# Modulation columns by one-column matmuls, the condition inside the constants, four tiles' statistics first, and QKV tails of two tiles in two 32-row groups

## The chip, the cores and the metric

The kernel runs on the 8 cores of one Trainium2 chip. Each core executes the same program on its own data; the time is that of the slowest core, in device microseconds, and the median of 3 runs before was 161.55 us (159.81 to 162.32). Cores share no data. One execution was also taken by the profiler.

## The reference

Two conditioned transformer blocks over x of 2 x 512 tokens of 144 features, 16 heads of 9 features:

```python
mod = silu(c) @ ada_w + ada_b                      # c: 144 numbers per batch
sh_msa, sc_msa, g_msa, sh_mlp, sc_mlp, g_mlp = split(mod, 6)
h = layer_norm(x) * (1 + sc_msa) + sh_msa
x = x + g_msa * attention(h, wq, wk, wv, wo)       # softmax over 512 keys
h = layer_norm(x) * (1 + sc_mlp) + sh_mlp
x = x + g_mlp * (gelu(h @ fc1_w + fc1_b) @ fc2_w + fc2_b)
# second block: the same, with a mixture of 4 experts (top 2) as its MLP
```

What the change touches is how shift and scale of each of the four norms come about (four "modulations", each a product of silu(c), 144 numbers and a one, with a 145 x 288 matrix), how the normalised x gets its scale and shift, and the QKV projection.

## The kernel before

A core owns one tile of 128 tokens of one batch, but the first block is computed for all four tiles of the batch, since keys and values of the second need them; the own tile comes first. The 144 features are split into a main part of 128 and a tail of 16 plus a row of ones (17 rows). Everything is placed by hand: each engine has one list of instructions, in the order in which the code is written, and waits on semaphores. Nothing is reordered by a scheduler.

The stage around the change is the start, up to the attention of the first block. For two tiles at a time (`u` is 0 or 1): VectorE takes statistics (`stats`), GpSimd raises variance to the power -1/2 (`rstd_of`), VectorE normalises (`normalise`, writes `z`), TensorE transposes (`transpose_z`), ScalarE applies scale and shift to the main part (`modulate`, writes `hT`), VectorE to the tail (`tails`, writes `hR`), TensorE projects (`project`: main part, then tail, for q and k), ScalarE copies q and k out (`qk_out`). Then q and k are cut into three bf16 parts on VectorE (first tile's queries and first head group's keys) and GpSimd (`split_keys`, `split_queries`), transposed by TensorE (`queries`, `keys`), copied by VectorE or ScalarE into `qT` and `kT`, and multiplied: `for_max` (scores for the row maximum, taken by `row_max`), `less_max` (scores with the maximum subtracted), `exponential` on ScalarE, `group_outputs` (probabilities times values). `values` and `gate_row` are interleaved between the first of these.

`columns(n)` on VectorE makes the shift and scale columns of norm n: four products of a transposed weight matrix `ada_c` with a broadcast row `silu_row`, each summed by its accumulator. `modulation(n)` makes the scale `ab_a` and offset `ab_b` of them. For n = 1 the columns stand between the key split and the copies of the keys. TensorE also runs `keep_warm`: matmuls of `warm`, 512 columns, whose result nobody reads.

Of the kernel before, what the change touches and what calls it, by code (L numbers as in the profile page):

```python
# [6 lines left out]
ALU = mybir.AluOpType  # L7
# [26 lines left out]
NMOD = 4  # L34
NG = 4 * D
# [28 lines left out]
CB_BANK = 3  # L64
# [41 lines left out]
def two_blocks(nc, x, cond, consts, ada_cols, ada_gates, wqkv, w_tails, w_parts, wo, wo_tails, w1, w2, b2, out):  # L106
    ctx = ExitStack()
    with ctx:
# [27 lines left out]
        w_tail = sb("w_tail", [P, NWT])  # L136
# [3 lines left out]
        ada_c = sb("ada_c", [P, 4 * NMOD, D + 1])  # L140
# [8 lines left out]
        NC_ = (P, 8, 8, E, 4)  # L149
        cst = sb("cst", [P, sum(NC_)])  # L150
        idf, ln_w, ln_b, gate_m, less = [cst[:, sum(NC_[:n]):sum(NC_[:n + 1])] for n in range(5)]
# [4 lines left out]
        c_row = sb("c_row", [P, D])  # L156
        silu_row = sb("silu_row", [P, D + 1])
        cols = sb("cols", [P, 4, 2, 2])
# [26 lines left out]
        NAMES = """x_in0 x_in1 cond_in consts_in ada0_in ada1_in ada2_in adag_in wq_in wt0_in wt1_in wf_in wt2_in w1_in w2_in  # L185
        wo_in we_in w2e_in out_done
        wt_pad hr_pad ones_p z_pad vs_pad qk_pad ones_o ones_h w_split h_split half_set table id_b silu_a one_v warm_v cb_tr cb_v cols_v mod_v gate_mm
# [37 lines left out]
        def _(sp):  # L225
            sp.dma_start(X[:, 0:TU, :], x[0:SU, :].rearrange("(c p) d -> p c d", p=P)).then_inc(s["x_in0"], 16)
            sp.dma_start(ada_c[:, 0:NMOD, :], ada_cols[:, 0:NMOD, :]).then_inc(s["ada0_in"], 16)
            sp.dma_start(cst[:, :], consts).then_inc(s["consts_in"], 16)
            sp.dma_start(X[:, TU:T, :], x[SU:S, :].rearrange("(c p) d -> p c d", p=P)).then_inc(s["x_in1"], 16)
            sp.dma_start(wq_m[:, :, :], wqkv.rearrange("l p f -> p l f")).then_inc(s["wq_in"], 16)  # L230
            sp.wait_ge(s["wt_pad"], 1)
            sp.dma_start(w_tail[0:RG, 0:3 * D], w_tails[:, 0:3 * D]).then_inc(s["wt0_in"], 16)
            sp.dma_start(ada_c[:, NMOD:2 * NMOD, :], ada_cols[:, NMOD:2 * NMOD, :]).then_inc(s["ada1_in"], 16)
            sp.dma_start(ada_g[:, :], ada_gates[0:P, :]).then_inc(s["adag_in"], 16)
            sp.dma_start(ada_gt[:, :], ada_gates[P:D + 1, :]).then_inc(s["adag_in"], 16)
            sp.dma_start(ada_c[:, 2 * NMOD:, :], ada_cols[:, 2 * NMOD:, :]).then_inc(s["ada2_in"], 16)
            sp.dma_start(w_tail[0:RG, 3 * D:], w_tails[:, 3 * D:]).then_inc(s["wt1_in"], 16)
            sp.dma_start(w_rest[:, 0:W_GATE], w_parts[:, 0:W_GATE]).then_inc(s["wf_in"], 16)
            sp.dma_start(wo_m[:, :, :], wo.rearrange("l p f -> p l f")).then_inc(s["wo_in"], 16)
            sp.dma_start(wo_t[:, :, :], wo_tails.rearrange("l p f -> p l f")).then_inc(s["wo_in"], 16)  # L240
            sp.dma_start(w1_m[:, 0:HID], w1[:, 0:HID]).then_inc(s["w1_in"], 16)
# [12 lines left out]
        def _(pool):  # L254
# [52 lines left out]
            pool.memset(w_tail[:, :], 0.0).then_inc(s["wt_pad"], 1)  # L307
            pool.memset(z[:, :, D:P + RP], 0.0).then_inc(s["z_pad"], 1)
            pool.memset(hR[:, :, :], 0.0).then_inc(s["hr_pad"], 1)
# [8 lines left out]
            rstd_of(0, 1)  # L318
            pool.wait_ge(ln[0]["y"], 2)
            pool.memset(hm0_last[R0:R0 + RG], 1.0).then_inc(s["ones_h"], 1)  # L320
# [20 lines left out]
            max_parts(0, 4)  # L341
            pool.wait_ge(s["wo_in"], 32)
# [42 lines left out]
        def _(act):  # L385
            act.dma_start(c_row[:, :], cond.partition_broadcast(P)).then_inc(s["cond_in"], 16)
# [8 lines left out]
            def modulate(n, u):  # L395
                w = P * len(tiles_of(n, u))
                act.wait_ge(s["mod_v"], 3 * (n + 1))
# [69 lines left out]
            act.wait_ge(s["cond_in"], 16)  # L467
            act.activation(silu_row[:, 0:D], c_row[:, :], ACT.Silu).then_inc(s["silu_a"], 1)
            preload(ACT.Exp, 2)
            act.wait_ge(s["consts_in"], 16)  # L470
            copy(idb[:, :], idf[:, :], s["id_b"])

            for u in range(U):
# [888 lines left out]
```

## Time and profile before

| | us |
|---|---|
| median of 3 runs | 161.55 (159.81 to 162.32) |
| the profiled execution, device time | 161.49 |
| its span on the slowest core (core 7) | 159.9 |
| what lies around the span | 1.6 |
| spans of the other cores | 154.7 to 159.2 |
| busy on core 7: TensorE, VectorE, ScalarE, GpSimd | 135.6, 100.2, 78.3, 67.9 |

The span runs from the first to the last instruction of a core. Busy time of TensorE includes the matmuls that only keep it busy. Cores differ in when their first transfer landed and in the granted TensorE clock of a few stretches.

### The profile page before, as it was taken

What the parts mean: (1) busy time and instruction counts of PE and PEld (TensorE: products, weight loads), DVE (VectorE), ACT (ScalarE), POOL (GpSimd) and SP (SyncE); (2) the same over time, 40 slices, a digit from 0 to 9 for tenths busy, and PEclk for the clock granted to TensorE, in tenths of its full rate; (3) what the DMA queues carried; (4) which work ended last, traced back from release to release, by engine and by line L of the source; (5) the groups of instructions that cost most, each with busy time, mean ns of one, the idle gap of its engine ahead of it and who ended that gap; (6) DMA issues with size and microseconds to landing.
All of it is one profiled execution on the core that took longest, in us unless ns stands there. A gap on an engine that the chain in (4) does not pass through costs nothing.

```text
span 159.9 us, 4585 instructions; the slowest of 8 cores (154.7 to 159.9 us)
## 1 busy us (share of the span) xinstructions
PE 135.6 (85%) x1562; PEld 84.8 (53%) x1562; DVE 100.2 (63%) x255; ACT 78.3 (49%) x114; POOL 67.9 (42%) x153
## 2 busy tenths in 40 slices
PE   5977968978999999798899789989773699578993
PEld 2324634754556565454566557674640256335982
DVE  0038686667766987897894628855869960145551
ACT  3041443359677685955678621182490556801420
POOL 7313146575586777777647104011001139801200
PEclk9999995599999999999999999999999557999999
DMA  4797659938500000000000000000000000000000
GB/s 43 116 246 246 147 112 233 168 115 187 227 0 4 4 0 4 6 2 4 0 4 4 0 0 0 4 4 0 0 0 4 0 0 4 0 0 2 4 0 18
DMA packets 5836, 7.65 MB, mean 48 GB/s; under 512 B 311, under 2 KB 4698, under 8 KB 5585
## 3 DMA queue, kind: packets, MB, share of 16 engines
q1 hardware_dynamic: 5671, 7.30, 18.5%
q10 hardware_dynamic: 144, 0.07, 1.1%
q8 instruction: 13, 0.21, 0.6%
q14 instruction: 8, 0.07, 0.1%
HBM read 7.29 MB, written 0.07 MB: 46 GB/s over the span
## 4 chain that ended last, share of the span: by engine, by line
PE 48%; DVE 15%; issue 11%; POOL 10%; ACT 6%; DMA 6%; DVEq 1%; POOLq 0%; ACTq 0%
PE ps L1038 9%; DMA X<-in_x 6%; PE ps L981 5%; DVE mx L652 5%; PE ps L963 5%; PE ps L1288 3%; PE ps L1258 3%; POOL wR L266 2%; ACT kT L393 2%; ACT prob L446 2%; PE ps L1174 2%; POOL wR L268 2%; POOL w_rest L268 2%; PE ps L828 2%; PE ps L870 2%
## 5 line engine op out<-in xcount | busy, mean ns | idle before, releaser
L652 DVE TENSOR_REDUCE mx<-ps 128x2 f32<-128x1024 f32 x40 | 48.4, 1221 | 10.9 <-PE ps L963 10.2
L446 ACT ACTIVATE prob<-ps 128x1024 f32<-128x1024 f32 x40 | 40.3, 1024 | 16.4 <-PE ps L981 15.4
L1038 PE MATMUL ps<-prob,vS 128*32 128x128 f32 x640 | 26.7, 289 | 0.0
L828 PE MATMUL ps<-warm 128*128 128x512 bf16 x69 | 19.9, 428 | 1.6 <-DVE warm L674 1.6
L963 PE MATMUL ps<-kT,qT 54*128 54x512 bf16 x80 | 17.2, 421 | 4.3 <-ACT prob L446 1.7
L1038 PEld LDWEIGHTS ps<-prob,vS 128*32 128x32 f32 x640 | 15.8, 113 | 8.1 <-issue 6.7
L981 PE MATMUL ps<-qmT,kT 56*128 56x128 bf16 x320 | 17.8, 231 | 1.8 <-DVE qmT L657 1.8
L259 POOL TENSOR_TENSOR rstd<-ve,minus_half 128x2 f32<-128x2 f32 (+1 forms) x7 | 4.9, 697 | 32.8 <-DVE ve L572 32.8
L283 POOL CAST qk<-mx 128x4 bf16<-128x4 f32 x20 | 4.0, 201 | 28.2 <-DVE mx L652 26.9
L981 PEld LDWEIGHTS ps<-qmT,kT 56*128 56x128 bf16 x320 | 10.3, 99 | 10.5 <-issue 10.0
L828 PEld LDWEIGHTS ps<-warm 128*128 128x128 bf16 x69 | 7.2, 108 | 9.5 <-issue 5.4
L266 POOL TENSOR_SCALAR wR<-w_rest,cst 102x288 bf16<-102x288 f32 (+1 forms) x20 | 10.2, 511 | 2.2 <-POOL w_rest L268 2.0
L399 ACT ACTIVATE hT<-ps,ab_b,ab_a 128x256 f32<-128x256 f32 (+1 forms) x7 | 3.8, 549 | 12.9 <-PE ps L836 10.3
L393 ACT ACTIVATE kT<-ps 128x1024 bf16<-128x1024 bf16 x7 | 6.9, 1039 | 6.1 <-PE ps L922 6.1
L657 DVE COPY qmT<-ps 128x256 bf16<-128x256 bf16 x20 | 5.7, 284 | 6.5 <-PE ps L1019 6.5
L563 DVE BATCH_NORM_STATS2 st<-X 128x6 f32<-128x144 f32 x13 | 3.7, 304 | 9.5 <-DMA X<-in_x 8.8
L963 PEld LDWEIGHTS ps<-kT,qT 54*128 54x128 bf16 x80 | 4.5, 97 | 8.3 <-issue 7.4
L298 POOL TENSOR_TENSOR w<-w,gates 128x288 f32<-128x288 f32 (+1 forms) x12 | 8.8, 776 | 0.0
L1019 PE MATMUL ps<-idb,qk 128*128 128x128 bf16 x40 | 5.9, 231 | 2.5 <-POOL qk L285 2.5
L268 POOL TENSOR_TENSOR wR<-w_rest,wR 102x288 bf16<-102x288 f32 (+1 forms) x10 | 7.4, 735 | 1.5
L268 POOL TENSOR_TENSOR w_rest<-w_rest,wR 102x288 f32<-102x288 f32 (+1 forms) x10 | 7.3, 733 | 1.5
L393 ACT ACTIVATE qT<-ps 128x512 bf16<-128x512 bf16 (+1 forms) x7 | 5.4, 777 | 4.8 <-PE ps L883 2.1
(149 smaller groups left out, 224.6 us busy)
## 6 DMA issues: line engine op xcount, KB each, us to landing
w<-in_w SPq DMA_DIRECT2D x1, 1296.0 KB, 17.3
w_m<-in_w SPq DMA_DIRECT2D x1, 1152.0 KB, 9.1
w_rest<-in_w_parts SPq DMA_DIRECT2D x1, 919.6 KB
ada_c<-in_ada_cols SPq DMA_DIRECT2D x2, 290.0 KB, 8.8
ada_c<-in_ada_cols SPq DMA_DIRECT2D x1, 580.0 KB, 9.7
wq_m<-in_wqkv SPq DMA_DIRECT2D x1, 432.0 KB, 8.6
X<-in_x SPq DMA_DIRECT2D x2, 144.0 KB, 9.4
ada_g<-in_ada_gates SPq DMA_DIRECT2D x1, 288.0 KB
```

What stands on the lines that cost most here:

```text
L266: pool.tensor_scalar(part, rest, less[0:RP, 2 + n:3 + n], 1.0, ALU.mult, ALU.mult).then_inc(s["w_split"], 1)
L268: pool.tensor_tensor(part if n else rest, rest, part, ALU.subtract).then_inc(s["w_split"], 1)
L298: pool.tensor_tensor(to, to, by, ALU.mult).then_inc(s["gated"], 1)
L393: act.activation(out_, in_, ACT.Copy).then_inc(sem_, 1)
L446: act.activation(prob[:, g % PROBS, 2 * pp:2 * pp + 2, :, :], ps[:, b:b + 2, :].rearrange("p b (c q) -> p b c q", c=T), ACT.Exp, scale=1.0 ...
L652: v.reduce_max(mx[:, j % 2, 2 * n:2 * n + 2], ps[:, b:b + 2, :], AX.X, negate=True).then_inc(q["mx"], 1)
L657: v.tensor_copy(qmT[:, g % 2, :, :].rearrange("p n s -> p (n s)"), psb[other_bank(l, 2 * g + 3)][:, 0:2 * P]).then_inc(q["qm_ev"], 1)
L828: mm(ps[:, bank, :], warm[:, 0:P], warm[:, :], start=True, stop=True)
L963: last = mm(ps[:, b + hh, :], qT[rows, j % 2, n, :], kT[rows, n, :], start=True, stop=True)
L981: last = mm(ps[:, b + hh, c * P:(c + 1) * P], kT[rows, k % NPAIR, c * P:(c + 1) * P], qmT[rows, g % 2, pp, :], start=True, stop=True)
L1019: last = pe.transpose(psb[other_bank(l, 2 * g + 3)][:, pp * P:(pp + 1) * P], qk[:, 0, j, 4 * m + 2 * pp:4 * m + 2 * pp + 2, :], idb[:, :])
L1038: last = mm(ps[RG * h:RG * (h + 1), bank, c0:c0 + P], vS[:, m, c, h, :], prob[:, g % PROBS, h, c, :], start=(c == 0), stop=(c == T - 1), t ...
```

## The change

- The host no longer sends transposed weights for the modulation. `ada_b` and `ada_bt` hold the weights with the 144 (plus one) condition features on partitions, and `columns` moves to TensorE: per norm and per column (main and tail of shift and scale) a matmul over 128 rows and one over 17 rows, with the weights as stationary operand and one moving column, `silu_c`. Norm 0 has 8 such matmuls in bank 0, right after the 30 warm matmuls and ahead of the first transposes. The other three norms have 24 together, after `queries(0, 0)` and ahead of `keys(0)`; three of four warm matmuls there go. Three more go ahead of `project(0, 1)`, with two transposes of `silu_row`.
- VectorE loses all `columns` and the modulations of norms 1 to 3. ScalarE copies the 12 columns, GpSimd works out all three modulations in four small instructions after `max_parts(0, 4)`. The broadcast of silu(c) for the gate rows moves from TensorE and ScalarE to two copies on GpSimd.
- The condition comes as two columns of the constants, which ScalarE's queue fetches. x arrives in a layout that gives each partition one run of 1152 B for two tiles rather than two of 576 B, and its second half is fetched second. The second block's QKV weights are fetched later.
- VectorE takes the statistics of all four tiles before it normalises.
- The tails of two tiles stand on partitions 0 to 31 and 32 to 63 (scale, offset and tail weights are there twice), so each tail product of the QKV projection and of the values uses 32 rows in place of 128. The zero filling of `w_tail` and `hR` goes.

```diff
+            def columns(norms, bank):
+
+                pe.wait_ge(s["silu_a"], 2)
+                pe.wait_ge(s["ada1_in" if norms[0] else "ada0_in"], 32)
+                for i, n in enumerate(norms):
+                    for m in range(NMOD):
+                        lo, w = (m // 2 * 2 * P + m % 2 * (P, RP)[m // 2], (P, RP)[m // 2])
+                        to = ps[0:w, bank, i * NMOD + m:i * NMOD + m + 1]
+                        mm(to, ada_b[:, n, lo:lo + w], silu_c[:, 0:1], start=True, stop=False, skip_group_check=True)
+                        last = mm(to, ada_bt[:, n, lo:lo + w], silu_c[0:KT_, 1:2], start=False, stop=True, skip_group_check=True)
+                    last.then_inc(s["cols_mm"], 1)
...
             queries(0, 0, 0, NPAIR, 7)
-            keep_warm(4, 4)
+            columns((1, 2, 3), CB_BANK)
+            keep_warm(4, 1)
             keys(0)
```
```diff
+            def modulations():
+
+                shift, scale = cols[:, :, :, 0], cols[:, :, :, 1]
+                pool.wait_ge(s["cols_a"], 1)
+                pool.tensor_scalar(one_plus[:, :, :], scale, 1.0, None, ALU.add).then_inc(s["mod_p"], 1)
+                pool.wait_ge(s["mod_p"], 1)
+                pool.tensor_tensor(ab_a[:, 1:], one_plus[:, :, :], ln_w[:, 1:], ALU.mult).then_inc(s["mod_p"], 1)
+                pool.tensor_tensor(ab_p[:, 1:], one_plus[:, :, :], ln_b[:, 1:], ALU.mult).then_inc(s["mod_p"], 1)
+                pool.wait_ge(s["mod_p"], 3)
+                pool.tensor_tensor(ab_b[:, 1:], ab_p[:, 1:], shift, ALU.add).then_inc(s["mod_p"], 1)
```
```diff
-                    mm(ps[:, QKV_BANK[l][t], k0:c1], hR[:, u, (t % TU) * P:(t % TU + 1) * P],
-                       w_tail[:, W_QKV[l] + k0:W_QKV[l] + c1], start=False, stop=True).then_inc(s["qkv_mm"], 1)
+                    rows = slice(RG * (t % TU), RG * (t % TU + 1))
+                    mm(ps[:, QKV_BANK[l][t], k0:c1], hR[rows, u, (t % TU) * P:(t % TU + 1) * P],
+                       w_tail[rows, W_QKV[l] + k0:W_QKV[l] + c1], start=False, stop=True).then_inc(s["qkv_mm"], 1)
```
```diff
             stats(0, 0)
-            v.wait_ge(s["silu_a"], 1)
-            v.wait_ge(s["one_v"], 1)
-            columns(0)
+            stats(0, 1)
             normalise(0, 0)
-            v.wait_ge(s["consts_in"], 16)
-            modulation(0)
-            stats(0, 1)
-            v.wait_ge(s["hr_pad"], 1)
+            modulation()
+            normalise(0, 1)
             tails(0, 0)
-            normalise(0, 1)
             tails(0, 1)
```

In TensorE's list, from the second tail projection (L858) to the second group of keys, stood before (`qk` are query or key parts, `warm` the idle matmuls, `kT,qT` is `for_max`):

```order
L858 MATMUL ps<-w_tail,hR 128x288 x2
L903 MATMUL ps<-idb,qk 128x128 x8
L828 MATMUL ps<-warm 128x512 x4
L922 MATMUL ps<-idb,qk 128x128 x8
L828 MATMUL ps<-warm 128x512 x2
L963 MATMUL ps<-kT,qT 128x512 x2
```

In the changed kernel the same place begins as follows; the last four of these rows end the first norm's group, and its like follows twice more:

```order
L867 MATMUL ps<-w_tail,hR 128x288 x2
L924 MATMUL ps<-idb,qk 128x128 x8
L905 MATMUL ps<-silu_c,ada_b 128x1
L906 MATMUL ps<-silu_c,ada_bt 128x1
L905 MATMUL ps<-silu_c,ada_b 128x1
L906 MATMUL ps<-silu_c,ada_bt 128x1
L905 MATMUL ps<-silu_c,ada_b 102x1
L906 MATMUL ps<-silu_c,ada_bt 102x1
```

and it ends so:

```order
L905 MATMUL ps<-silu_c,ada_b 102x1
L906 MATMUL ps<-silu_c,ada_bt 102x1
L836 MATMUL ps<-warm 128x512
L943 MATMUL ps<-idb,qk 128x128 x8
L836 MATMUL ps<-warm 128x512 x2
L984 MATMUL ps<-kT,qT 128x512 x2
```

24 one-column matmuls now stand ahead of the keys' transposes (L922, now L943) in place of three warm ones.

On VectorE, the end of the key split, the first keys' copies and the first row maxima stood before as

```order
L219 TENSOR_TENSOR qk<-sp_v,qk 128x2x4x9
L631 SCALAR_TENSOR_TENSOR ada_c,cols<-ada_c,silu_row 128x145 x4
L699 COPY kT<-ps 128x512 x2
L638 SCALAR_TENSOR_TENSOR ab_a<-cols,cst 128x2
L639 SCALAR_TENSOR_TENSOR ab_p<-cols,cst 128x2
L641 TENSOR_TENSOR ab_b<-ab_p,cols 128x2
L652 TENSOR_REDUCE mx<-ps 128x2 x4
```

and stand now as

```order
L219 CAST qk<-sp_v 128x2x4x18
L221 TENSOR_TENSOR qk<-sp_v,qk 128x2x4x9
L712 COPY kT<-ps 128x512 x2
L671 TENSOR_REDUCE mx<-ps 128x2 x4
L676 COPY qmT<-ps 128x256
```

The columns and the modulation of norm 1 are gone from between the split, the copies and the maxima.

## Rows read from the trace of the kernel before

**Rows 1.** Spans and mean granted clock of three cores.
```profile
core 0: 155.9 us, clock 0.967
core 1: 157.6 us, clock 0.957
core 7: 159.9 us, clock 0.947
```

**Rows 2.** Core 7, chain that ended last, 0 to 45 us: start, us, what.
```profile
1.07 9.06 DMA X<-in_x
...
22.03 0.44 POOL qk L211
...
24.71 1.01 PE ps L922 x8
...
35.99 0.26 ACT gates L393
...
40.74 0.57 PE ps L1038 x16
```

**Rows 3.** Core 7, TensorE 0 to 30 us: start, us, operation [idle before <-releaser].
```profile
1.61 9.49 PE L828 MATMUL ps<-warm 128*128 128x512 bf16 x30 [1.61 <-DVE warm L674]
12.95 0.30 PE L836 MATMUL ps<-cst,z 128*128 128x128 f32 x1 [1.85 <-DVE z L587]
...
19.87 0.61 PE L903 MATMUL ps<-idb,qk 128*128 128x128 bf16 x8
20.32 1.03 PE L828 MATMUL ps<-warm 128*128 128x512 bf16 x4
22.15 0.61 PE L922 MATMUL ps<-idb,qk 128*128 128x128 bf16 x8 [0.81 <-DVE qk L219]
...
23.82 0.39 PE L963 MATMUL ps<-kT,qT 54*128 54x512 bf16 x2 [0.63 <-DVE kT L699]
24.71 1.01 PE L922 MATMUL ps<-idb,qk 128*128 128x128 bf16 x8 [0.50 <-POOL qk L219]
```

**Rows 4.** Core 7, VectorE 9 to 30 us.
```profile
10.23 0.52 DVE L563 BATCH_NORM_STATS2 st<-X 128x6 f32<-128x144 f32 x2 [8.76 <-DMA X<-in_x]
...
11.40 0.31 DVE L631 SCALAR_TENSOR_TENSOR ada_c<-ada_c,silu_row 128x145 f32<-128x145 f32 x1
...
12.45 0.62 DVE L587 TENSOR_SCALAR z<-X,mv,rstd 128x144 f32<-128x144 f32 x2
...
23.26 0.74 DVE L699 COPY kT<-ps 128x512 bf16<-128x512 bf16 x2
```

**Rows 5.** Core 7, ScalarE before 24 us.
```profile
16.22 0.90 ACT L393 ACTIVATE qk<-ps 128x288 f32<-128x288 f32 x2 [1.93 <-PE ps L858]
...
17.15 0.56 ACT L399 ACTIVATE hT<-ps,ab_b,ab_a 128x256 f32<-128x256 f32 x1
```

**Rows 6.** Core 7, TensorE at 146 us: four-column matmuls with 128x128 weights.
```profile
146.39 0.36 PE L1269 MATMUL ps<-cst,hT 128*128 128x4 f32 x2
146.61 1.58 PE L1258 MATMUL ps<-hT,w_m 128*128 128x128 f32 x12
```

**Rows 7.** Core 1, TensorE, then ScalarE: the stretch of rows 2 and 3.
```profile
22.96 0.39 PE L963 MATMUL ps<-kT,qT 54*128 54x512 bf16 x2 [0.62 <-DVE kT L699]
23.86 0.61 PE L922 MATMUL ps<-idb,qk 128*128 128x128 bf16 x8 [0.50 <-POOL qk L219]
...
33.29 0.28 ACT L393 ACTIVATE gates<-ps 128x144 f32<-128x144 f32 x1
```

**Rows 8.** Core 7 by stretches: us, then busy of PE, PEld, DVE, ACT, POOL, PEclk, DMA.
```profile
20.00:24.00 4.00, 2.56 (x25) 1.31 (x22) 3.45 (x19) 1.68 (x5) 1.69 (x4) 1.00 0.53 112
24.00:28.00 4.00, 3.50 (x18) 1.97 (x17) 2.73 (x6) 1.32 (x2) 2.61 (x7) 0.56 1.03 233
28.00:32.00 4.00, 3.95 (x24) 2.92 (x22) 2.47 (x3) 1.45 (x3) 2.09 (x6) 0.59 0.90 167
```

**Rows 9.** Core 0, the same view.
```profile
24.00:28.00 4.00, 3.05 (x26) 1.96 (x24) 3.34 (x4) 1.92 (x5) 2.94 (x10) 1.00 1.08 185
```

**Rows 10.** Core 7, GpSimd, then TensorE, 43 to 54 us.
```profile
47.29 0.20 POOL L283 CAST qk<-mx 128x4 bf16<-128x4 f32 x1 [0.55 <-DVE mx L652]
50.77 0.28 PE L1019 MATMUL ps<-idb,qk 128*128 128x128 bf16 x2
```

**Rows 11.** Core 7, around the columns of norms 2 and 3 (chain, then VectorE).
```profile
98.90 0.65 PE ps L828 x3
120.05 3.49 DVE L652 TENSOR_REDUCE mx<-ps 128x2 f32<-128x1024 f32 x3 [1.14 <-PE ps L963]
```

More of the change, by code:

```diff
@@ L34 @@
 NMOD = 4
+AW = 2 * (P + NPART * (DT + 1))
 NG = 4 * D
@@ L148, in two_blocks @@
         gates = sb("gates", [P, 4, D])
-        NC_ = (P, 8, 8, E, 4)
+        NC_ = (P, 8, 8, E, 4, 2)
         cst = sb("cst", [P, sum(NC_)])
-        idf, ln_w, ln_b, gate_m, less = [cst[:, sum(NC_[:n]):sum(NC_[:n + 1])] for n in range(5)]
+        idf, ln_w, ln_b, gate_m, less, c_col = [cst[:, sum(NC_[:n]):sum(NC_[:n + 1])] for n in range(6)]
         ln_w = ln_w.rearrange("p (n k) -> p n k", n=4)
@@ L695, in _ @@
                 split(v, q["spv"], NSPLIT_Q + u * NSPLIT_K, 1, slice(u * TU, (u + 1) * TU), heads_of(0), sp_v)
-            columns(1)
             for n in range(2):
@@ L743, in _ @@
             variance_eps(1, 1)
-            columns(2)
             normalise(1, 1)
             normalise_parts(1, 1)
-            modulation(2)
             modulated_parts(1, 1)
@@ L765, in _ @@
                 split(v, q["spv"], NSPLIT_Q + u * NSPLIT_K, 1, slice(u * TU, (u + 1) * TU), slice(0, NH), sp_v)
-            columns(3)
-            modulation(3)
             for i in range(NU[1]):
@@ L1307, in filled, with twice @@
         return np.concatenate([w, np.zeros((rows - len(w),) + w.shape[1:], np.float32)])
+    def twice(w, under):
+        return np.concatenate([filled(tail(w, under, 1), RG)] * 2)
     ada_wb = [np.concatenate([f[L0 + "ada_w"], f[L0 + "ada_b"][None]]), np.concatenate([f[L1 + "w_adaln"], f[L1 + "b_adaln"][None]])]
-    ada_cols = []
-    for w in ada_wb:
-        for lo in (0, 3):
-            parts = [w[:, m * D:(m + 1) * D].T for m in (lo, lo + 1)]
-            ada_cols += [c[0:P] for c in parts] + [filled(tail(c, np.zeros((1, D + 1), np.float32))) for c in parts]
+    ada_all = np.zeros((D + 1, 4, AW), np.float32)
+    for n in range(4):
+        for m in range(2):
+            w = ada_wb[n // 2][:, (n % 2 * 3 + m) * D:(n % 2 * 3 + m + 1) * D].T
+            under = np.zeros((1, D + 1), np.float32)
+            t = tail(w, under) if n in PART_NORMS else twice(w, under)
+            ada_all[:, n, m * P:(m + 1) * P] = w[0:P].T
+            ada_all[:, n, 2 * P + m * RP:2 * P + m * RP + len(t)] = t.T
     ada_gates = np.concatenate([w[:, m * D:(m + 1) * D] for w in ada_wb for m in (2, 5)], axis=1)
@@ L1345, in _lay_out @@
         tiles = f["x"][b].reshape(T, P, D)
-        cores.append({**shared, "x": np.concatenate([tiles[own:], tiles[:own]]).reshape(S, D), "cond": f["cond_1152"][b:b + 1]})
+        c = f["cond_1152"][b]
+        cores.append({**shared, "x": np.concatenate([tiles[own:], tiles[:own]]).transpose(1, 0, 2),
+                      "consts": np.concatenate([consts, c[0:P, None], filled(c[P:D, None])], axis=1)})
     return cores
```

140 lines of the change are left out of this document (75 added, 65 removed).

## The prediction

> **What bounds the kernel now.** I read four views in this order. The spans of the cores first [rows 1]: core 7 sets the time, and core 1 ends 2.3 us, core 0 4.0 us ahead of it, so a cost that falls on the early cores alone is partly free. Then the chain that ended last [rows 2]: the start is bound by x (9.06 us from issue to landing), after which the work goes from engine to engine without slack until the key split. There the chain passes through GpSimd's split of the second head group's keys, which TensorE waits for, and from 24.71 us through TensorE and ScalarE to the first gate row at 35.99 us. Then each engine's own list in that stretch: TensorE has only 4 warm matmuls between the queries' transposes (to 20.48) and the keys' (22.15, of which 0.81 us is plain waiting) [rows 3], and VectorE copies the keys at 23.26 although they were transposed at 22.76, because the columns of norm 1 stand in between [rows 4]. Last the stretches with their granted clock: core 7 ran at about half clock from 24 to 32 us [rows 8], core 0 at full clock [rows 9]. Core 1 took 9.43 us from the second group of keys to the gate row (23.86 to 33.29) [rows 7], core 7 11.28 (24.71 to 35.99) [rows 2]; so half clock over that stretch costs 1.85 us.
>
> The change takes work off VectorE and puts it on TensorE, and the question is what it costs there.
>
> **The price of a one-column matmul.** No row has one. The nearest are the two passes of the four-column logits matmul: they start at 146.39, and the next instruction with the same weight size starts at 146.61, so 0.11 us per pass with 128 columns of weights [rows 6]; the moving side, four columns, explains none of it. An fp32 matmul is two passes. With 102 weight columns I take 0.11 x 102/128 = 0.088. From below, the row for 16 passes with 32 weight columns each in 0.57 us, 0.036 a pass [rows 2], though each of those loads a quarter as much. From above, 0.22 should the loads halve their pace at half clock. I take 0.11 and 0.088, since the shape is that of rows 6. The matmuls over 17 rows have as many weight columns as those over 128; no row prices a short one apart.
>
> The Trainium skill (TensorE: Matmul & The Clock Gate, LDWEIGHTS) says the load's time goes by the columns and not by the rows, so that a 32x128 load costs as much as a 128x128 one. By that rule the 17-row matmuls cost the full price; without it they might be at the lower bound, and the sum below would be some 1.5 us less.
>
> **The block of 24.** 48 passes: 24 x 0.11 + 24 x 0.088 = 4.75 us, starting at 20.45 on core 7 where the queries' transposes end. It ends at 25.2. One warm matmul (0.21), then the keys' transposes, 0.61, to 26.05; VectorE is free now and copies at once, the first half in 0.41, so `for_max` of the first pair starts at about 26.6 rather than 23.82, and the second group of keys at 27.0 rather than 24.71 (the 0.50 us that TensorE waited for GpSimd is absorbed). That is **+2.3 us** at full clock. The gap that was there before (1.67 us from 20.48 to 22.15) is already counted, and so is what VectorE saves (0.5 us at the copies). From here TensorE and ScalarE carry the chain, GpSimd's slack does not help, and I find no later stage that would give it back: in the middle the cycle of maxima, GpSimd, TensorE runs with waits on both sides, so all of it moves by the same amount.
>
> **The clock behind the block.** On core 7 the clock fell behind a stretch in which TensorE was busy 2.56 of 4 us [rows 8]. The block is a longer stretch of matmuls that are almost nothing but weight loads. I expect the clock to fall on every core at its end, and to come back after the dense work that follows. On core 7: the block's last 0.7 us becomes 1.4, the warm matmul and the keys go from 0.82 to about 1.45 (the eight transposes took 1.01 at half clock, 0.61 at full, in rows 3), so +1.3 with rounding; what follows then costs 1.2 of the full 1.85, as less of it is left; and 1.85 was paid already. Core 7: 2.3 + 1.3 + 1.2 - 1.85 = **+2.95**. Core 1, at full clock before: 2.3 + 1.3 + 1.2 = +4.8, which takes it to 162.4 before the start is counted. Core 0 gets the same and stays below.
>
> **The start.** The first norm's 8 matmuls are 16 passes, 8 x 0.11 + 8 x 0.088 = 1.6 us. They begin when the 30 warm matmuls end, 11.10 on core 7 [rows 3], if their weights have landed, and end at 12.7. z before was ready from 12.45 on with its columns (four at 0.25) in front; now a second set of statistics, 1.2 us from 10.23 to 11.40 by the first [rows 4], stands there: 12.6. So core 7 starts its first transposes at about 13.05 instead of 12.95, **+0.1 to 0.2**. On the early cores the 1.6 us is in full on the path, since there the warm matmuls end last: core 1 +0.5, core 0 +1.6. What comes after is bound by ScalarE: it copies q and k of two tiles without a pause from 16.22 to 17.12 and then applies the scale at 17.15 [rows 5]. So the earlier z of the third and fourth tile, the two transposes and the three warm matmuls removed from ahead of `project(0, 1)`, and a second tail product that overlaps the first in another row group are all worth nothing: the first tail of each pair ends when it did. From below, x could land up to 0.5 us earlier with half as many pieces and the weights behind it; from above 0.5 late if the new weights land after 11.6.
>
> **The rest at nothing.** GpSimd's four small instructions, by L283 0.20 us each and some 0.1 more for each wait, are about 1.2 us in front of `max_parts(0, 5)`, which had 0.55 idle [rows 10]. It is 0.65 late, but its result is used by TensorE's L1019 at 50.77 only, 2.9 us after it was done. The two broadcast copies fall into time in which GpSimd waits for the key split. On VectorE columns and modulation of norm 2 lie beside TensorE's second-layer products: z is ready while TensorE still runs its warm matmuls to 99.55 [rows 11]. Those of norm 3 end at 118.9 and the first maximum waits another 1.14 us for its scores [rows 11]. So what VectorE loses there is worth 0, at most 0.1. The later fetch of the second block's weights has some 80 us.
>
> The 32-row tail products switch the array's tiling. In the chain the switch between L1038 (column groups), L981 (row halves) and full matmuls shows no gap, so I price it at 0. The Trainium skill (TensorEngine Tiling (Array Packing), Key Properties) says that changing the tiling mode drains the engine. By that, four switches in the first projections and eight around the four `values` would each wait for the pipe, an estimate of at most 0.1 us, or about 1 us more in all; the sum leaves it out.
>
> **The sum.** Core 7: 159.9 + 2.95 + 0.15 = 163.0. Core 1: 157.6 + 4.8 + 0.5 = 162.9. With 1.6 us around the span, **164.6 us**, 3.1 above the profiled execution's 161.49, which stands at the median (161.55).
>
> **The rivals.**
> - *The clock stays.* If the block keeps the clock at full, core 7 even gets back what it lost: 2.3 - 1.85 + 0.15 = +0.6, and core 1 at +2.8 is then 160.4, core 7 160.5. Time **162.1**. For it: core 0 kept full clock in the stretch in which core 7 lost it [rows 9]. Against: that core's warm matmuls stood there, and three of those four are gone now.
> - *The passes are cheap.* At 0.036 a pass the block is 1.7 us, which fits into the gap before 22.15. Then VectorE's saved 0.5 us is up against GpSimd's key split (TensorE waits for it to 24.71), so nothing is gained there, but the clock may stay up on core 7: **159.7 to 161.5**. Rows 6 speak against it.
> - *Slower by clearly more than 2%.* The one mechanism is the clock at half for a second stretch: the block slows itself from its middle (2.4 us doubled, +1.7 over my 0.7) and the work behind pays the full 1.85 rather than 1.2. From about 1.5 us of block at half clock on this decides. Core 1 then gets +7.1: 165.2, time **166.8**.
> - *Faster than 158.3.* It needs the cheap passes, full clock on core 7 (-1.85) and x a microsecond earlier at once.
>
> **How the numbers follow.** Clock falls at the block's end, 164.6 within about 1 either way: 0.50. Clock stays, 162.1: 0.25. Cheap passes: 0.10. Longer half clock, 166.8: 0.12. Faster: 0.03. A change of 2% (3.2 us) is about what a measurement of this kernel can tell from none; the bound above is 164.8. The forecast's half splits almost evenly over it (0.27 within, 0.23 above), the next two lie within (0.34 with a little for faster), the last above. Faster 0.04, within 2% 0.60, slower 0.36. The range reaches from 161.0 (rival one, less the start's lower bound) to 166.5.
>
> **What would show it.** In the changed profile: the 16 passes of the first group and the 48 of the second, with 1.6 and 4.75 us or more from first to last start; TensorE's wait ahead of the keys' transposes gone; the keys' copies on VectorE right behind them; granted clock below 1 in the stretch after the block on cores 0 to 4 too; ScalarE's first gate copy at about 39 us on core 7 instead of 35.99, and all stages behind it as long as before. A block under 3 us, or the clock at full behind it, makes the forecast too high; a stage after 60 us that got shorter would be a gain that I have missed.

## The result and the profile after

The changed kernel takes 178.19 us (176.03 to 178.31), the kernel before 161.55 (159.81 to 162.32) beside it: a ratio of 1.1045, with an interval of 1.0978 to 1.1112. The forecast of 164.6 and its range are missed by far: +16.6 us instead of +3. Four of the kernels in the table below have no ratio, because in most of their executions the cores of one die ran at a lower granted clock than those of the other; every time is the median over all executions of its kernel.

The cores of the profiled execution fall into two groups, where before they lay between 154.7 and 159.9 [rows 1]:

```profile
core 0: 174.2 us, clock 0.860
core 1: 168.9 us, clock 0.919
core 2: 166.5 us, clock 0.918
core 3: 168.5 us, clock 0.919
core 4: 176.1 us, clock 0.855
core 5: 166.6 us, clock 0.918
core 6: 174.1 us, clock 0.863
core 7: 168.4 us, clock 0.919
```

So two things are to be explained: some 8.5 to 12 us that every core lost, and 6 to 8 more on cores 0, 4 and 6, which set the time.

What every core lost is seen on core 7. TensorE, start and duration in us, as in rows 3:

```profile
10.56 0.28 PE L905 MATMUL ps<-silu_c,ada_b 128*128 128x1 f32 x2
...
12.76 0.33 PE L844 MATMUL ps<-cst,z 128*128 128x128 f32 x1
...
14.72 2.13 PE L861 MATMUL ps<-wq_m,hT 128*128 128x288 f32 x4
...
21.26 0.33 PE L905 MATMUL ps<-silu_c,ada_b 128*128 128x1 f32 x2
21.52 0.38 PE L906 MATMUL ps<-silu_c,ada_bt 17*128 17x1 f32 x2
21.83 0.38 PE L905 MATMUL ps<-silu_c,ada_b 128*128 128x1 f32 x2
...
28.14 0.59 PE L905 MATMUL ps<-silu_c,ada_b 128*128 128x1 f32 x2
28.66 0.58 PE L906 MATMUL ps<-silu_c,ada_bt 17*128 17x1 f32 x2
...
30.90 0.61 PE L836 MATMUL ps<-warm 128*128 128x512 bf16 x1
```

Read the starts, not the durations. The group of 8 runs from 10.56 to 12.76, 2.2 us where 1.6 was forecast, and the four 288-column products behind it take 2.13 us at half clock. In the kernel before, core 7 ran them at full clock:

```profile
14.43 1.21 PE L853 MATMUL ps<-wq_m,hT 128*128 128x288 f32 x4
```

The block of 24 runs from 21.26 to 30.90: 9.64 us where 4.75 was forecast. A matmul of two passes starts 0.31 us before the next at full clock (21.52 to 21.83) and 0.52 at half (28.14 to 28.66).

Where the 0.31 us goes is seen in the weight loads (PEld). Core 2, full clock, each load by itself:

```profile
10.25 0.19 PEld L905 LDWEIGHTS ps<-silu_c,ada_b 128*128 128x128 f32 x1
10.36 0.19 PEld L905 LDWEIGHTS ps<-silu_c,ada_b 128*128 128x128 f32 x1
10.56 0.18 PEld L906 LDWEIGHTS ps<-silu_c,ada_bt 17*128 17x128 f32 x1
10.67 0.18 PEld L906 LDWEIGHTS ps<-silu_c,ada_bt 17*128 17x128 f32 x1
```

The second load of a matmul starts 0.11 us after the first, over 128 rows and over 17. From the last load over 128 rows to the first over 17 it is 0.20 us, and the same on the way back. So each change of the number of rows costs some 0.09 us.

VectorE and ScalarE of core 7, the rows that answer to rows 4 and the first gate of rows 2:

```profile
4.82 0.52 DVE L585 BATCH_NORM_STATS2 st<-X 128x6 f32<-128x144 f32 x2 [3.35 <-DMA X<-in_x]
...
6.92 0.62 DVE L609 TENSOR_SCALAR z<-X,mv,rstd 128x144 f32<-128x144 f32 x2
...
32.47 0.76 DVE L712 COPY kT<-ps 128x512 bf16<-128x512 bf16 x2 [9.44 <-PE ps L943]
```
```profile
43.66 0.29 ACT L412 ACTIVATE gates<-ps 128x144 f32<-128x144 f32 x1
```

x is there 5.4 us earlier than before (4.82 against 10.23), and z at 6.92 instead of 12.45, but TensorE is at its warm matmuls and the group until 12.76, where its first transposes started at 12.95 before; next to nothing comes of it. VectorE waits 9.44 us for the keys, and the first gate is 7.7 us later than in rows 2 (43.66 against 35.99); the span of this core grew by 8.5.

What cores 0, 4 and 6 lost on top is in the granted clock. Core 4, then core 2, by stretches (columns as in rows 8):

```profile
24.00:28.00 4.00, 4.00 (x18) 3.88 (x18) 0.00 (x0) 0.00 (x0) 3.06 (x9) 0.50 1.14 222
...
48.00:52.00 4.00, 4.00 (x43) 2.35 (x46) 1.91 (x3) 2.87 (x5) 0.88 (x2) 0.50 0.03 6
...
56.00:60.00 4.00, 4.00 (x52) 1.81 (x45) 1.52 (x2) 1.89 (x2) 0.75 (x4) 0.50 0.00 0
```
```profile
28.00:32.00 4.00, 3.67 (x23) 2.43 (x24) 1.30 (x3) 0.18 (x1) 0.00 (x0) 0.50 1.04 182
32.00:36.00 4.00, 3.55 (x26) 2.01 (x24) 3.44 (x4) 2.53 (x4) 1.49 (x6) 0.96 0.43 114
```

On core 2 the clock is at 1.2 GHz until 32.3 us (from 22.0) and then back; on core 4 from 23.3 to 60.8, 37.5 us on end, with TensorE busy for 3.67 to 4.00 us of every 4. Cores 0 and 6 have 30.7 us of it. Before, the longest such stretch in this part was 6.8 us.

The two groups of cores differ in one thing. On the five good cores the clock was back (at 32.2 to 34.5 us) before the first 32-row product of `values` started (33.0 to 35.5). On cores 0, 4 and 6 it was still at half when that product started at 36.0, and all four of them began at half clock.

### The profile page after: what moved, and what is told of

The parts are those of the page before. It is cut to its first block, busy times and chain, and to the rows that moved or that the text cites. A ratio compares the mean times of both kernels' runs of the same rounds, so it can differ in the third digit from the quotient of the medians.

```text
span 176.1 us, 4654 instructions; the slowest of 8 cores (166.5 to 176.1 us)
## 1 busy us (share of the span) xinstructions
PE 155.1 (88%) x1613; PEld 98.9 (56%) x1618; DVE 95.3 (54%) x214; ACT 77.9 (44%) x114; POOL 67.9 (39%) x157
## 4 chain that ended last, share of the span: by engine, by line
PE 69%; DVE 10%; issue 8%; POOL 7%; ACT 3%; DVEq 0%; POOLq 0%; ACTq 0%
PE ps L1059 9%; PE ps L836 7%; PE ps L1002 6%; PE ps L984 6%; DVE mx L671 4%; PE ps L906 3%; PE ps L905 3%; PE ps L1311 3%; PE ps L1196 2%; PE ps L1176 2%; PE ps L1281 2%; PE ps L861 2%; POOL wR L270 2%; PE ps L943 2%; PE ps L1040 2%
## 5 line engine op out<-in xcount | busy, mean ns | idle before, releaser
L1059 PE MATMUL ps<-prob,vS 128*32 128x128 f32 x640 | 27.9, 299 | 0.0
L984 PE MATMUL ps<-kT,qT 54*128 54x512 bf16 x80 | 19.0, 467 | 3.0 <-DVE mx L671 1.0
L1059 PEld LDWEIGHTS ps<-prob,vS 128*32 128x32 f32 x640 | 16.5, 116 | 8.9 <-issue 7.5
L1002 PE MATMUL ps<-qmT,kT 56*128 56x128 bf16 x320 | 18.9, 242 | 1.8 <-DVE qmT L676 1.7
L836 PE MATMUL ps<-warm 128*128 128x512 bf16 x58 | 17.6, 448 | 2.0 <-DVE warm L693 1.6
L1002 PEld LDWEIGHTS ps<-qmT,kT 56*128 56x128 bf16 x320 | 10.9, 103 | 11.3 <-issue 11.2
L836 PEld LDWEIGHTS ps<-warm 128*128 128x128 bf16 x63 | 6.7, 111 | 9.4 <-issue 5.8
L676 DVE COPY qmT<-ps 128x256 bf16<-128x256 bf16 x20 | 5.7, 286 | 10.1 <-PE ps L1040 10.0
L1040 PE MATMUL ps<-idb,qk 128*128 128x128 bf16 x40 | 6.4, 249 | 2.7 <-POOL qk L289 2.6
L213 POOL CAST qk<-qk 128x288 bf16<-128x288 f32 (+1 forms) x6 | 3.0, 505 | 14.4 <-DVE qk L221 14.2
```

The source lines that it names most:

```text
L676: v.tensor_copy(qmT[:, g % 2, :, :].rearrange("p n s -> p (n s)"), psb[other_bank(l, 2 * g + 3)][:, 0:2 * P]).then_inc(q["qm_ev"], 1)
L836: mm(ps[:, bank, :], warm[:, 0:P], warm[:, :], start=True, stop=True)
L984: last = mm(ps[:, b + hh, :], qT[rows, j % 2, n, :], kT[rows, n, :], start=True, stop=True)
L1002: last = mm(ps[:, b + hh, c * P:(c + 1) * P], kT[rows, k % NPAIR, c * P:(c + 1) * P], qmT[rows, g % 2, pp, :], start=True, stop=True)
L1040: last = pe.transpose(psb[other_bank(l, 2 * g + 3)][:, pp * P:(pp + 1) * P], qk[:, 0, j, 4 * m + 2 * pp:4 * m + 2 * pp + 2, :], idb[:, :])
L1059: last = mm(ps[RG * h:RG * (h + 1), bank, c0:c0 + P], vS[:, m, c, h, :], prob[:, g % PROBS, h, c, :], start=(c == 0), stop=(c == T - 1), t ...
```

## The experiments

Each kernel changes the kernel before or the one after. They were timed in four batches, and the kernel before took 160.71, 160.56, 160.24 and 160.60 us in them. "Against before" is the ratio to the kernel before in the same batch, with its 95% interval. "Core spans" are those of all cores in all executions, lowest, median and highest. "Fed" means that warm matmuls or repeated products stand between the others.

| kernel | us | against before | core spans |
|---|---|---|---|
| before (52 executions) | 160.2 to 160.7 | | 154.1, 156.8, 160.8 |
| after | 178.19 | 1.1045 (1.0978 to 1.1112) | 166.1, 168.8, 176.3 |
| before + block | 166.99 | 1.0376 (1.0283 to 1.0469) | 161.1, 163.8, 166.2 |
| before + block, fed | 169.41 | 1.0532 (1.0474 to 1.0590) | 163.2, 165.8, 168.2 |
| before + group of 8 | 161.79 | 1.0075 (1.0048 to 1.0103) | 156.5, 159.0, 160.1 |
| before + 32-row tails | 167.53 (166.08 to 169.68) | | 154.8, 160.8, 168.1 |
| of these in the projections only | 160.59 | 1.0011 (0.9969 to 1.0052) | 154.3, 156.9, 160.9 |
| of these in the values only | 168.28 (167.10 to 170.60) | | 155.3, 160.8, 169.1 |
| values over rows 0 to 31 | 169.06 (164.44 to 170.47) | | 155.2, 158.8, 168.9 |
| the added wait only | 160.18 | 0.9976 (0.9932 to 1.0021) | 154.0, 157.0, 159.5 |
| values only, fed | 167.05 | 1.0401 (1.0284 to 1.0518) | 155.5, 157.9, 165.7 |
| after, tails over 128 rows | 170.96 | 1.0661 (1.0550 to 1.0771) | 164.8, 166.7, 172.6 |
| after without the block | 168.34 | 1.0418 (1.0253 to 1.0583) | 156.9, 160.9, 169.4 |
| after without one-column matmuls | 165.42 (157.78 to 167.15) | | 154.3, 155.6, 165.2 |
| before + layout of x | 159.58 | 0.9928 (0.9893 to 0.9962) | 154.0, 156.6, 158.9 |
| before + condition in rows | 158.55 | 0.9839 (0.9761 to 0.9918) | 154.3, 155.6, 157.8 |
| early | 157.70 | 0.9831 (0.9756 to 0.9905) | 152.3, 154.2, 156.7 |

In the kernels without a ratio the low clock lies on single cores of both dies, on others each time, and it goes with one edit. In all 52 executions of the kernel before no core had a mean clock under 0.925, and none of the 20 with the projections' tails alone or the added wait alone did. In each of the 22 executions of the kernel before with 32-row values (all tails, values only, rows 0 to 31, fed) one to six of the eight cores were under 0.92.

### First: the block, the rest, and the transfers

**The block alone**, on the kernel before:

```diff
             queries(0, 0, 0, NPAIR, 7)
-            keep_warm(4, 4)
+            block(4)              # 24 matmuls of one column, over 128 and 17 rows by turns
+            keep_warm(4, 1)
             keys(0)
```

> The kernel before with nothing but a stand-in for the block: 24 fp32 matmuls of one moving column (the same weight shapes, taken from the QKV weights, result unread) in place of three of the four warm matmuls ahead of the keys' transposes; VectorE keeps its columns. If the block alone makes the change slow, by its passes of 0.155 us at full and 0.26 at half clock and by the clock that falls in it, this kernel takes 170 to 176 us. If the start (the first group of 8, x earlier, the 32-row tails) is what costs, it stays under 165 us.

166.99 us. The forecast had +2.3 for the block and some 2.5 for the clock behind it on an undisturbed core; it costs 6.3 in the kernel and 7.0 on the median core. Core 5, TensorE, from the first pass to the warm matmul behind the last:

```profile
19.71 0.33 PE L1096 MATMUL ps<-silu_row,wq_m 128*128 128x1 f32 x2
...
28.27 0.61 PE L828 MATMUL ps<-warm 128*128 128x512 bf16 x1
```

8.56 us, with the clock falling inside the block at 23.9. At 0.155 and 0.133 a pass (128 and 102 weight columns, the change of rows included) it would be 6.9 at full clock. The time lies between the two theories: the block costs 6 of 16 us and is not all.

**After without the block**:

```diff
-            act.wait_ge(s["cols_mm"], 4)
+            act.wait_ge(s["cols_mm"], 1)
...
-            columns((1, 2, 3), CB_BANK)
-            keep_warm(4, 1)
+            pe.wait_ge(s["ada1_in"], 32)
+            keep_warm(4, 4)
```

> The changed kernel without the block of 24: norms 1 to 3 take their scale and shift from whatever the warm matmuls left in that bank, so their modulation is left out of the computation; four warm matmuls stand there as before. If the block is the cause of all of the loss, the time comes back to 161 us or less; as x now lands 2 to 6 us earlier, 157 to 161. If the first group and the 32-row tails cost something too, 163 to 168.

168.34 us, just above the second range: some 9 to 10 us go with the block, and 7.6 over the kernel before are left. Core 6 kept its clock until 120 us and had a span of 156.9; core 0, at 167.0, was at half clock from 12.2 to 15.6 and again from 46.4 to 56.6. So what is left is not the same on all cores. A part of core 0's span is something else: from 138.5 to 165.8 us it had a granted clock of 0.81, as cores 1 to 3 had late in this execution.

**The two changes of transfers**:

```diff
-    sp.dma_start(X[:, 0:TU, :], x[0:SU, :].rearrange("(c p) d -> p c d", p=P)) ...
+    sp.dma_start(X[:, 0:TU, :], x[:, 0:TU, :]) ...           # layout of x
...
-    act.dma_start(c_row[:, :], cond.partition_broadcast(P)) ...
+    act.dma_start(c_row[:, :], cond) ...                     # 128 equal rows
```

> The kernel before with only the host layout of x changed (one run of 1152 B per partition for two tiles). If the number of pieces made x late, x lands at about 4 us on all cores, and the slowest core gains up to 3 us: 158 to 160. If the fetch of the condition that reads one HBM row for all partitions is what held the queues back, x still lands at 6 to 10 us and the time is 161 to 162.

> The kernel before with only the condition's fetch changed: the host sends 128 copies of the row, and each partition reads its own. If 128 reads of one HBM row were what held the queues back, x lands at about 4 us here and the time is 158 to 160. If it was the number of pieces of x, nothing moves: 161 to 162.

159.58 and 158.55 us. Each gains a little, the condition's more. With the layout x landed at 6.3 to 8.0 us, so its latest landing came 2.1 us earlier; with the condition as 128 rows it landed at 3.9 to 4.4 on all cores, where before it was 6.0 to 10.1. VectorE of core 7 in that kernel, against 10.23 in rows 4:

```profile
4.33 0.52 DVE L563 BATCH_NORM_STATS2 st<-X 128x6 f32<-128x144 f32 x2 [2.87 <-DMA X<-in_x]
```

### Second: the group, the tails, and a fed block

**After without any one-column matmul**: as above, and `columns((0,), COL_BANK)` gone too.

> The changed kernel without any of its 64 one-column passes: neither the group of 8 behind the warm matmuls nor the block of 24 (four warm matmuls stand in the block's place). The modulation columns of all four norms are left out, VectorE and GpSimd work on constant columns; everything else of the change stays (layout of x, condition in the constants, statistics first, 32-row tails, the three warm matmuls gone). Theory A: the group of 8 alone makes the rest of the change slow, by its 2.4 us and by the half clock of 3.4 us behind it; then this kernel falls back to 157.5 to 160. Theory B: the 32-row tails and the missing warm matmuls cost the clock by themselves; then it stays at 164 to 168, near the 168.3 of the kernel without the block, with stretches of half clock at 12 to 17 us as there.

165.42 us, theory B in the time, with a picture that neither theory had: the median core needs 155.6, less than before's 156.8, but in the profiled execution three cores (160.3 to 163.4) sit at half clock from 24 us on for 17.1, 17.1 and 23.9 us. The group cannot be the cause of those. It is also a matter of luck whether a core is struck: in one execution of five none was (lowest mean clock 0.956), and that one took 157.78 us.

**The group alone** behind the 30 warm matmuls of the kernel before:

> The kernel before with 16 one-column passes behind its 30 warm matmuls, their results unused; nothing is left out. They take 2.3 to 2.5 us at full clock. z is ready at about 12.5 us there, so 0 to 1.5 us of it lies beside the wait for x. Theory A (the group costs its time and then the clock): half clock for about 3.4 us from 12 to 17 us on several cores, and 162.5 to 164.5 us. Theory B (the group costs only its time): full clock, and 160.5 to 162.

161.79 us, 1.2 more (2.2 on the median core). Core 3, TensorE; it answers to the stretch after 12.95 in rows 3:

```profile
10.87 0.28 PE L891 MATMUL ps<-warm 128*128 128x1 f32 x2
...
13.07 0.33 PE L836 MATMUL ps<-cst,z 128*128 128x128 f32 x1
...
14.73 2.13 PE L853 MATMUL ps<-wq_m,hT 128*128 128x288 f32 x4
```

2.2 us of group, then half clock for 3.4 us on five of eight cores: theory A in its mechanism, but the time lies in the range of theory B.

**The 32-row tails alone**: two copies of the tail weights, transposes of 64 columns, products over `rows`, and the wait of the first gate row for the values.

```diff
+    rows = slice(RG * (t % TU), RG * (t % TU + 1))
-    mm(to, hR[:, u, c:c + P], w_tail[:, ...
+    mm(to, hR[rows, u, c:c + P], w_tail[rows, ...
...
```

> The kernel before with the 32-row tails alone: two copies of the tail weights, transposes of 64 columns, the tail products of two tiles in two row groups, the last pass of the first gate row behind the four values. Nothing is left out. Theory A (the tails are worth nothing either way): 160 to 161.5, and the granted clock as before. Theory B (a 32-row product counts less towards the clock, and the switches of tiling drain the engine): half clock behind the projections or behind the values on most cores, 162.5 to 166.

167.53 us: above both ranges. The edit that was priced at nothing costs 7 us by itself, more than the block. It does so only on some cores: in the profiled execution core 0 took 165.3 with the clock at half from 25.7 us on for 27.3 us, core 1 took 154.8 and kept full clock through this part.

**The fed block**: a warm matmul behind each pair of the block's 24.

> The kernel before with the same block of 24 one-column matmuls as in the run with the block alone, and one warm matmul behind each of the 12 pairs of them... that is 12 warm matmuls more, about 2.6 us at full clock. Nothing is left out. Theory A (half clock makes a good part of the block's price): the clock stays at full, the block takes 7.2 + 2.6 = 9.8 us, hardly more than the 8.6 to 9.4 us that it took unfed, and nothing behind it is late: 164.5 to 167, no slower than the 167.0 of the block alone. Theory B (the block's own duration is all of it): the warm matmuls are added on top, 169 to 171.

169.41 us, theory B in the time. Feeding does not hold the clock: it fell on all eight cores, at 24.3 us on core 0, for 6.8 to 13.7 us as without feeding. Core 0 shows something else:

```profile
21.45 0.39 PE L828 MATMUL ps<-warm 128*128 128x512 bf16 x1
21.67 0.26 PE L1096 MATMUL ps<-silu_row,wq_m 128*102 128x1 f32 x2
21.86 0.33 PE L1097 MATMUL ps<-silu_row,wq_m 17*102 17x1 f32 x2
22.13 0.39 PE L828 MATMUL ps<-warm 128*128 128x512 bf16 x1
```

Behind a warm matmul the first two passes take 0.19 us, the next two 0.27. The first weight load is hidden under the 512 columns ahead of it; one-column passes have nothing to hide the next load under.

### Third: which tails

**The projections only, the values only.**

> The kernel before with the 32-row tail products in the projections alone; the four values products go over 128 rows, of which the rows from 32 on belong to the other tile or are zero, so their sums aren't the reference's. Theory A (the values in the attention's first part bring the long half clock): 160 to 162 us, no stretch of half clock over 7 us before 60 us. Theory B (the projections do): 165 to 168, and stretches of 10 us and more from about 24 us.

> The kernel before with the 32-row tail products in the four values products alone, with the last pass of the first gate row behind them; the projections' tails go over 128 rows, of which some belong to the other tile, so their sums aren't the reference's. Theory A (the values): 165 to 168 us, and stretches of half clock of 10 us and more from about 24 us on some cores. Theory B (the projections): 160 to 162.

160.59 and 168.28 us, theory A in both. It is the four small values products, 8 passes of 144 columns in all. Core 4 of the values kernel by stretches, TensorE under it:

```profile
20.00:24.00 4.00, 3.31 (x18) 1.89 (x18) 3.09 (x7) 1.02 (x1) 2.73 (x8) 0.67 0.97 214
...
44.00:48.00 4.00, 4.00 (x42) 2.10 (x36) 2.33 (x3) 2.05 (x2) 1.73 (x5) 0.50 0.00 0
```
```profile
22.36 0.85 PE L872 MATMUL ps<-wq_m,hT 128*128 128x144 f32 x2
23.13 0.84 PE L874 MATMUL ps<-w_tail,hR 32*128 32x144 f32 x2
23.91 0.61 PE L968 MATMUL ps<-kT,qT 54*128 54x512 bf16 x2
```

The clock falls at 21.3 us. In the kernel before it fell in this part too, on core 6 at 21.6, on core 5 at 23.9 and on core 7 at 24.5 [rows 8]; but there it was back after 3.4 to 6.8 us, and here it takes 30.7. At full clock the values products get longer too. Core 0 of the kernel before, then core 3 of the values kernel:

```profile
26.96 0.48 PE L870 MATMUL ps<-wq_m,hT 128*128 128x144 f32 x2 [0.58 <-ACT vS L393]
27.28 0.41 PE L871 MATMUL ps<-w_tail,hR 128*128 128x144 f32 x2
27.53 0.27 PE L1019 MATMUL ps<-idb,qk 128*128 128x128 bf16 x2
```
```profile
26.19 0.48 PE L872 MATMUL ps<-wq_m,hT 128*128 128x144 f32 x2 [0.39 <-ACT vS L395]
26.60 0.51 PE L874 MATMUL ps<-w_tail,hR 32*128 32x144 f32 x2
27.04 0.29 PE L1024 MATMUL ps<-idb,qk 128*128 128x128 bf16 x2
```

0.57 us became 0.85, but 0.19 us of it was waiting before (0.58 against 0.39). From the first values product to the first gate product core 0 before took 7.33 us and core 3 here 7.80, so at full clock the longer products cost about 0.5 us.

**After with tails over 128 rows**, everything else of the change kept.

> The changed kernel with only the tails undone: tail weights of 128 rows with zeros below, tail products over 128 rows, transposes of 17 columns; the group of 8, the block of 24 and all else of the change stay. Nothing is left out. Theory A (the 32-row tails bring the long stretches of half clock, the block and the group the rest): no stretch of half clock over 14 us, all cores within 165 to 169 as the best cores of the changed kernel, and 168 to 170.5 us. Theory B (the block's clock fall is what lasts): some cores stay at half clock for 20 us and more all the same, and 175 to 178 us.

170.96 us, a little above the range of theory A. 7.2 us less than the changed kernel (5.9 when each is taken from the kernel before beside it), and in the profiled execution the slow group of cores is gone; the longest stretch at half clock is 13.7 us, and the median core (166.7) is where the good cores of the changed kernel are. In one of its four executions, of 174.24 us, three cores took 170.2 to 172.6 us at a mean clock of 0.88 to 0.90, so long stretches are rarer without the 32-row tails and not excluded. Core 4 shows the values at half clock:

```profile
35.94 0.85 PE L880 MATMUL ps<-wq_m,hT 128*128 128x144 f32 x2
36.58 0.69 PE L881 MATMUL ps<-w_tail,hR 128*128 128x144 f32 x2
37.20 0.61 PE L982 MATMUL ps<-kT,qT 54*128 54x512 bf16 x2
```

One tile's values at half clock take 1.26 us here and 1.55 with 32 rows (22.36 to 23.91 above).

**Early**, a candidate beyond both:

```diff
-            keep_warm(3, 30)
+            keep_warm(3, 22)
...
             normalise(0, 1)
+            columns(1)
             tails(0, 1)
```

with both changes of transfers and the second block's weights fetched late.

> A candidate beyond both kernels: the kernel before with the condition laid out on 128 rows and x laid out by partition, 22 warm matmuls in place of 30, the second block's weights fetched late, and the columns of norm 1 in VectorE's wait ahead of the second tails. Nothing is left out, and no one-column matmul and no 32-row tail is in it. If x lands at 4 us on all cores, the first transposes start at 7.7 us rather than 9.4 and nothing takes it back: 156 to 157.5. If the shorter warm-up or the earlier work lets the clock fall on some core, 158 to 160.

157.70 us, 0.2 over the first range, and on core 6 the first transposes start at 7.78, where rows 3 have 12.95 for core 7:

```profile
7.78 0.27 PE L837 MATMUL ps<-cst,z 128*128 128x128 f32 x1
```

It beats both kernels; from the kernel with the condition in rows alone (158.55) its time cannot be told apart, though its median core is 1.4 us faster.

### Fourth: what it is in the values

**The added wait only** (`pe.wait_ge(s["v_mm"], T)` ahead of the gate row's last pass), **32 rows in one row group** (`hR[0:RG]`, `w_tail[0:RG]`, no wait), and **the values fed** (each 128-row product issued twice).

> The kernel before with the added wait alone: TensorE waits for the four values products ahead of the last pass of the first gate row. Nothing is left out. Theory A (the 32-row products make the long half clock): 160 to 161.3 us, clock as before. Theory B (the wait does): 165 to 169, with stretches of half clock of 10 us and more.

> The kernel before with the tail products of the four values over rows 0 to 31 of operands that are zero from row 17 on, all in the first row group, without the added wait. Nothing is left out. Theory A (a product over 32 rows as such makes the long half clock): 165 to 169 us, with stretches of 10 us and more from 21 to 26 us on some cores. Theory B (the change of row group or the wait does): 160 to 161.5.

> The kernel with the 32-row tails in the values alone, and in each of the four values the 128-row product issued twice (2 passes, about 0.45 us each time, the first result overwritten); its projections' tails take in rows that don't belong, as in that kernel. Theory A (32-row work weighs too little for the clock, and full work around it makes up for it): fewer long stretches of half clock, and 161 to 165 us in spite of 1 to 1.8 us more work. Theory B (the 32-row products lower the clock whatever stands around them): 168 to 171.

160.18, 169.06 and 167.05 us. The wait costs nothing. The 32-row product as such costs all of it, in one row group and with the same numbers in it. Core 6 of that kernel by stretches; the clock was down for 17.1 us:

```profile
28.00:32.00 4.00, 3.95 (x18) 2.02 (x18) 1.91 (x3) 0.79 (x3) 1.87 (x6) 0.50 0.74 145
...
36.00:40.00 4.00, 4.00 (x33) 2.31 (x32) 1.52 (x2) 2.10 (x4) 1.40 (x3) 0.50 0.85 316
```

The fed kernel lies between its two theories: 1.2 us under the unfed one in spite of more work, but still with stretches of 17.1 and 20.5 us. It doesn't settle why.

Taken over all profiled executions, the stretches at half clock divide cleanly by what ran in them. On 14 cores a 32-row values tail started while the clock was down; those stretches lasted 17.1 to 37.5 us. On 21 cores a 128-row one did; those lasted 3.4 to 13.7 us. Where the clock was down in this part but none of these tails ran in it, it was back after 3.4 to 10.2 us in the kernels with 32-row tails too, as on core 2 of the changed kernel. (A long stretch also takes in more of these products, but none with 128-row tails was long.)

## Why the prediction was wrong

The steps that failed are three: the price of the one-column passes, which left out the changes between 128 and 17 rows; the clock, which fell inside the block and behind the first group and not at the block's end; and the 32-row values products, which were priced at nothing.

**The price of a one-column matmul.** Too small by 40 to 50%: 0.11 and 0.088 us a pass were taken, 0.155 and 0.133 measured (128 and 102 weight columns), at half clock 0.26 and 0.215. The step's reading of rows 6 was right for a pass that follows one over the same rows: there the second load starts 0.11 us after the first. What it left out is that the 24 matmuls alternate between 128 and 17 rows, and each change adds 0.09 us: 24 times that is 2.2 us of the 6.9. No run here has the 128-row matmuls together and the 17-row ones together, so whether those 2.2 us can be had back is not shown. The Trainium skill (TensorE: Matmul & The Clock Gate, LDWEIGHTS) has the load's time go by the columns of the weights and not by the rows; the trace agrees, since the second load follows after 0.11 us over 17 rows as over 128.

**The block of 24.** Forecast 4.75 us, measured 9.64 on core 7. The measured price alone gives 6.9, the rest is the clock, which fell inside the block, 2.4 us behind its start on core 7 (23.7), and not at its end. This is the rival "slower by clearly more than 2%" in its mechanism, though it had the time at 166.8. That rival's own sum started from the small price.

**The clock behind the block.** It fell on every core, as the step said. In the kernel with the block alone it was down for 6.8 to 13.7 us; block and clock together cost 6.3 us of the kernel's time and 7.0 on the median core, where the terms of an undisturbed core made 4.8.

**The start.** The forecast was +0.1 to 0.2 on core 7, from 16 passes of 1.6 us. They took 2.2, and the clock fell behind them on six of eight cores, which the step did not have at all: the group alone costs 1.2 us. The early x was sized at 0.5 us at most and came 5.4 us earlier; it bought 0.2 us, since the 30 warm matmuls and the group ended at 12.76. What had held x back was mostly the condition's transfer: the number of its pieces accounts for some 2 us of the latest landing (10.1 to 8.0), the condition for nearly 6 (10.1 to 4.4).

**The rest at nothing.** GpSimd's four modulations are seen on core 7 at 52.61 to 53.71; they and VectorE's columns of norms 2 and 3 were not tested apart. The values of 32 rows are the largest error of the forecast, and it lay in a sentence that priced the row groups at 0 because L1038 and L981 showed no gap [rows 2]. Alone they cost 7 to 8.5 us, and 5.9 to 7.2 of the changed kernel's 16.6. Two different things were missed:
- The products get longer. Main and tail product of one tile take 0.57 to 0.64 us together at full clock with 128 rows and about 0.85 with 32, so some 0.25 more for each of the four tiles, of which about 0.5 us in all reaches the first gate product; at half clock it is 1.26 and 1.55. The Trainium skill (TensorEngine Tiling (Array Packing), Key Properties) has the engine drained at each change of tiling mode, and the prediction named about 1 us by it and left that out of the sum. The trace agrees in this, that every 32-row tail between 128-row products comes with such a loss, though it does not show that the drain is what takes the time. The loss that reached the first gate product is half of what was named, and the same rule would have put a term on the 17-row matmuls of the block, where the prediction had none.
- The clock stays down. Where it had fallen by 26 us and a 32-row tail then ran, it took 17.1 us and more to come back, as said above. That and the longer products make 6 to 9 us on the cores that it strikes (162.7 to 165.6 us in the kernels with 32-row tails or values alone, against a median of 156.8 before), and in the profiled executions it strikes one to three of eight, which is enough, as the slowest core is the time.

In the projections the 32-row products cost nothing (1.0011), as the forecast said. There the tail products of two tiles got shorter, from 0.97 to 0.68 us at full clock (start to start, core 0 of the kernel before and of the one with the projections alone), and they stand ahead of the place where the clock falls.

**The sum.** Group 1.2, block 6.3 and tails 7.0, each alone, make 14.5 of 16.6. Group and block together, with all else of the change but the 32-row tails, make 10.7, 3.2 more than the two alone; the three warm matmuls removed ahead of `project(0, 1)` and the second fall of the clock both lie there. Which of them it is stays open. Open is also why a 32-row product keeps the clock down: the shape is shown to be the cause, the way it acts is not.

## What to carry to other kernels

Price a run of matmuls with few moving columns by its weight loads, and then count how often the number of rows changes in it: here every change cost almost as much as a load. Before a product is cut to fewer rows on a path where the clock falls now and then, ask how long it stays down with it: the values products got longer by the cut even at full clock, and one core in eight that stays at half clock is enough to lose 7 us. Compare all cores of all executions, since the best core of the kernel with the 32-row tails (154.8) was almost as fast as the best one before (154.1).

## What the runs showed of the hardware

- A transfer that reads one row of memory into 128 partitions held back the transfers beside it: with the condition as one row x landed at 6.0 to 10.1 us, with 128 equal rows at 3.9 to 4.4, for 1.6% of the kernel's time (0.8 to 2.4).
- A TensorE that is busy 3.67 to 4.00 of every 4.00 us, and 4.00 in each of the last three such stretches, stayed at 1.2 GHz for 37.5 us (core 4 of the changed kernel).
- In fp32 passes of one column the weight loads start 0.11 us apart over the same rows, and 0.20 us apart where 17 rows follow 128 or the other way round (core 2 of the changed kernel, full clock). At half clock, at 24.7 to 25.4 us of the same core, the two are 0.17 and 0.35.
- Half clock with a 32-row product in it lasted 17.1 to 37.5 us on 14 cores, with the same product over 128 rows 3.4 to 13.7 us on 21.
